# The near mask of the conv block issued by ScalarE's queue instead of SyncE's

### What does this kernel compute?

```python
x = x + tanh(g_xattn[0]) * conv_block(ctx, ctx, layernorm(x), ssm_kernel, D, 8)
x = x + tanh(g_ffn[0])   * ternary_ffn(layernorm(x), w1, w3, w2)
x = x + tanh(g_xattn[1]) * cross_attention(layernorm(x), ctx, Wq, Wk, Wv)
x = x + tanh(g_ffn[1])   * moe(layernorm(x), gate_w, gate_b, shared and 16 routed experts)

# conv_block, for each of 16 heads of 8 channels
kv  = einsum('bhil,bhjl->bijhl', k, v)
y   = irfft(rfft(kv) * rfft(ssm_kernel))[..., :L]      # causal convolution along l
out = y + kv * D
out = einsum('bijhl,bhil->bjhl', out, q)               # q is the normed x
```

### Which lines change?

The load of the near mask is issued by ScalarE, as its first instruction ahead of its table load. It is taken out of SyncE's list, whose later loads move up by one place. Its semaphore and its reader are the same.

```diff
             sp.dma_start(pk[:, 0:PK_FIRST], pack[:, 0:PK_FIRST]).then_inc(s_x, 16)
             sp.dma_start(ctx, ctx_in).then_inc(s_ctx, 16)
-            sp.dma_start(near_s, near_in).then_inc(s_near, 16)
             sp.dma_start(far_s, far_in).then_inc(s_far, 16)
             sp.dma_start(pk[:, PK_FIRST:], pack[:, PK_FIRST:]).then_inc(s_pack, 16)
             load_ternary(0, 0)
@@
         @block.scalar
         def _(act):
+            act.dma_start(near_s, near_in).then_inc(s_near, 16)
             nc.scalar.preload_act_table_set("silu_and_others")
             act.wait_ge(s_x, 16)
             act.wait_ge(s_ctx, 16)
```

### What does the profiler show before the change?

The page is one execution under the profiler, slowest core; times in us unless marked ns, Lnnn a source line. Parts: engine busy times, 40 slices in busy tenths (PEclk is TensorE's granted clock), DMA queues, the critical chain, the costliest instruction groups (busy, mean ns, idle before and its releaser), DMA issues.

```text
span 79.3 us, 1548 instructions; the slowest of 8 cores (78.1 to 79.3 us)
## 1 busy us (share of the span) xinstructions
PE 69.2 (87%) x569; PEld 58.9 (74%) x569; DVE 49.9 (63%) x143; ACT 35.7 (45%) x81; POOL 15.8 (20%) x36
## 2 busy tenths in 40 slices
PE   4964848989998899975899999999999999999960
PEld 4964734756996698854654877899898999989840
DVE  0266896777759835659368879897959782233020
ACT  6040866405640593556688132556073442726200
POOL 6053000544995906100000110200000000000000
PEclk9999555555599999999999999999999999999999
DMA  0969999999999999999999998999996000000001
GB/s 10 155 180 308 260 304 349 269 361 344 352 325 358 301 312 338 341 338 287 303 333 340 319 374 317 342 342 337 302 315 238 15 0 0 0 0 0 0 0 66
DMA packets 4326, 18.71 MB, mean 236 GB/s; under 512 B 480, under 2 KB 992, under 8 KB 3552
## 3 DMA queue, kind: packets, MB, share of 16 engines
q1 hardware_dynamic: 3312, 13.59, 53.3%
q0 software_dynamic: 1008, 5.05, 21.3%
HBM read 18.50 MB, written 0.13 MB: 235 GB/s over the span
## 4 chain that ended last, share of the span: by engine, by line
PE 73%; DVE 11%; issue 4%; ACT 4%; DMA 3%; POOL 1%; DVEq 0%
PE ps L1068 22%; PE ps L1094 13%; PE ps L856 5%; PE ps L847 5%; PE ps L916 4%; PE ps L979 4%; PE ps L1084 4%; DMA pk<-in_pack 3%; PE ps L942 3%; ACT pexp L508 2%; DVE tern L616 2%; PE ps L993 2%; DVE weighed_s L594 1%; PE ps L964 1%; PE ps L1029 1%
## 5 line engine op out<-in xcount | busy, mean ns | idle before, releaser
L744 DVE TENSOR_TENSOR wlow<-wpair,whigh 128x352 fp32r<-128x352 f32 x28 | 13.2, 518 | 0.0
L1094 PE MATMUL ps<-wpair,gt 128*128 128x256 f32 x44 | 10.8, 379 | 0.0
L1068 PE MATMUL ps<-whigh,xh 128*128 128x352 f32 x28 | 9.8, 351 | 0.0
L1068 PE MATMUL ps<-whigh,xl 128*128 128x352 f32 x28 | 9.0, 323 | 0.0
L839 PE MATMUL ps<-ones 128*128 128x128 f32 x42 | 7.8, 343 | 1.0 <-DVE ones L622 1.0
L1094 PEld LDWEIGHTS ps<-wpair,gt 128*128 128x128 f32 x44 | 8.0, 189 | 0.7
L839 PEld LDWEIGHTS ps<-ones 128*128 128x128 f32 x42 | 7.1, 253 | 1.2 <-DVE ones L622 1.0
L534 ACT ACTIVATE sg<-pr,rs3sq 128x352 f32<-128x352 f32 x8 | 4.7, 590 | 7.2 <-DVE pr L787 7.2
L1068 PE MATMUL ps<-wlow,xh 128*128 128x352 f32 x28 | 6.8, 322 | 0.0
L787 DVE TENSOR_TENSOR pr<-ps,s 128x352 f32<-128x352 f32 x8 | 4.2, 521 | 3.8 <-ACT s L528 2.2
L544 ACT COPY gt<-ps 128x384 f32<-128x384 f32 (+1 forms) x8 | 3.6, 450 | 5.2 <-PE ps L1084 5.1
(11 more groups left out here) (166 smaller groups left out, 135.4 us busy)
## 6 DMA issues: line engine op xcount, KB each, us to landing
wpair<-in_pairs SPq DMA_DIRECT2D x6, 1088.0 KB, 17.3
whigh<-in_pairs POOLq DMA_DIRECT2D x7, 704.0 KB, 10.3
wpair<-in_pairs SPq DMA_DIRECT2D x2, 960.0 KB, 14.3
wf<-in_w SPq DMA_DIRECT2D x4, 341.0 KB, 8.2
wf<-in_w SPq DMA_DIRECT2D x2, 384.0 KB, 11.7
ctxp<-in_wkv SPq DMA_DIRECT2D x1, 640.0 KB, 10.7
wshared<-in_shared SPq DMA_DIRECT2D x1, 608.0 KB, 25.1
near_s<-in_near SPq DMA_DIRECT2D x1, 320.0 KB, 5.0
```

The lines of the kernel that those rows point to most:

```text
L744: nc.vector.tensor_tensor(wlow[c % LBUF][:, up_at(w, k)], wpair[c][:, up_at(w, k)], whigh[c][:, up_at(w, k)].bitcast(F32), ALU.subtract).t ...
L1068: last = nc.tensor.matmul(hbank(c, w)[:, 0:HE if c == SHARED else C2], a, b, start=n == 0, stop=n == len(terms[w]) - 1)
L1094: last = nc.tensor.matmul(moe_acc, a, b, start=c == 0 and n == 0, stop=c == STEPS - 1 and n == len(terms) - 1, skip_group_check=True)
```

### How long did it take before?

| what | value |
|---|---|
| time, median of 3 (lowest to highest) | 81.33 us (80.92 to 82.23) |
| the profiled execution's own time | 81.24 us |
| its span, slowest core (core 4) | 79.3 us (all cores 78.1 to 79.3) |
| granted TensorE clock by core | 0.914 to 0.978 |
| busy share of the span | PE 87%, DVE 63%, ACT 45%, POOL 20% |
| bytes moved, mean rate | 18.71 MB, 236 GB/s |
| chain that ended last | PE 73%, DVE 11%, issue 4%, ACT 4%, DMA 3%, POOL 1% |
| VectorE's waits up to 14 us, core 4 | for x 2.5 us, for the near mask 1.2 us, for a score 0.5 us |

### Faster or slower?

The kernel now needs 1.7% more time.

The kernel with the change takes 82.61 us (median of 6 runs, 82.38 to 83.80) against 81.35 us before (6 runs): ratio 1.0167, 95% interval 1.0122 to 1.0212. It is slower by some 1.3 us. Medians are of all runs and ratios of the undisturbed ones alone, and the profiled execution with the change was a disturbed one of 83.80 us (cores 3 and 6 at 81.9 and 80.9 us, the others at 78.1 to 79.4), so its span isn't set against the span before. On every core x and ctx land later and the scores start later than before; the first product is later on six of the eight.

What follows compares the result with a forecast made beforehand. VectorE's wait for the mask was taken to bound the conv block's start: 0.7 to 0.9 us won less 0.4 for x gives 0.3 to 0.5, of which 0.3 us survives the weights: 81.0 us, range 80.2 to 81.9.

Steps and rivals of the forecast that it cites:

- the cost of sharing for x: At the head of the chain: x's 132 KB take 0.47 us, twice that if queues share evenly, so 0.4 us later.
- rival: At the kernel's start: the mask's larger descriptors go entirely ahead of x and ctx, 1.1 us, leaving 0.4 us lost, 81.8 us.
- The gain: At the conv block's first product: the earlier mask ends VectorE's wait, 0.7 us on core 4, about 0.9 on core 1.
- There is room: In DMA between 3 and 5.3 us: queues move only 29 to 102 GB/s in three slices, so the mask fits.
- The step on the weights: Behind the conv block: part of the 0.3 to 0.5 us gain is lost to weights landing no sooner, leaving 0.3 us.

### Why was the prediction wrong?

The prediction was 81.0 us in a range of 80.2 to 81.9; the kernel took 82.61 and so turned slower by 1.67% where 0.3 us of gain were forecast. The forecast's chain was: the mask, issued earlier, fits into a gap of the DMA traffic and leaves the path, which gains 0.7 to 0.9 us; x, at the head of the chain, shares the DMA engines with it and loses 0.4 us.

- **Main cause.** The mask's 320 KB now move among the bytes of x and ctx, which stand at the head of the chain and have to land before TensorE can form the first scores. In the mean of eight cores x lands 3.58 us after its issue instead of 2.41 and ctx 4.06 instead of 2.66; the scores start 1.23 us later and VectorE's first product 0.78 us later (on the latest core 1.28). With the mask issued from ScalarE at 2.12 us, behind x and ctx, both came back (2.51 and 2.70), though the mask itself was then late and the kernel 2.9% slower than before. With the mask issued first from SyncE and nothing from ScalarE, x landed 1.3 us later than before, and the kernel was 2.1% slower. With an 8 KB load from ScalarE at 0.73 us, and the mask left in SyncE's list, the time was that of before (1.0028).
- **The step that failed: the cost of sharing for x, put at 0.4 us.** It was worked out as if two queues shared by even bytes, so that x waited for 132 KB more. x waited 1.17 us longer. That is what all 320 KB take at 283 GB/s (1.13 us). With the mask issued as four loads of 80 KB one after the other, x was late by 0.32 us, near the 0.28 us that one of them takes. So x waits for about as much as is issued beside it as one load. The single rows in the traces agree: on every core with the change, 93 to 118 of the mask's 128 rows had been moved before the last row of x, which ended at 3.78 us in the mean instead of 2.53.
- **The cost for ctx was left out.** The sum of the prediction followed x alone; ctx stood in its rival only, without a price. ctx lands 1.4 us later, and all keys are built from it; on core 3 TensorE waits for ScalarE's keys until 7.22 us. With the mask issued at 1.02 us, between x and ctx, x was on time and the scores still started at 6.92 us: ctx alone is enough.
- **The gain was put too high.** The first scores were taken to be ready 0.6 us after TensorE starts on them. In the kernel with the change VectorE waits for them, and it begins 0.8 to 1.3 us after that start. In the kernel before, where the first product of core 4 begins at 6.97 us and its scores start at 5.62, the late mask then cost some 0.5 us at most, not 0.7.
- **"There is room" was a misreading.** The slices of 29 to 102 GB/s lay behind x and ctx and ahead of the mask's bytes. The mask did fill them, but from its issue on it also moved among x and ctx: on core 4 the slice from 2.25 to 3.0 us, in which 283 GB/s of x and ctx moved before, now has 150 GB/s, and the last row of x is moved only behind most of the mask's rows.
- **The other side was named, with too small a price.** The forecast's rival, all 320 KB ahead of x for 1.1 us, is what was measured for x. Setting it against a gain of 0.7 us gave 81.8; with ctx and a smaller gain it is 82.6.
- **From the first product to the time.** The mean first product is 0.78 us later and the latest one 1.28 us (8.49 instead of 7.21). In the other five runs of the kernel with the change the mean span of a core is 79.6 us and that of the slowest core 80.7; in five later runs of the kernel before they are 78.6 and 79.6. So a core loses 1.0 us in the mean and the slowest one 1.2, near the 1.26 us of the medians. On cores where TensorE runs at the 1.2 GHz level through nearly the whole conv block (on core 6 by the spacing of its matmuls, shown at the end), the way from the first product to the end is the same in both kernels: 72.4 us on core 4 before (6.97 to 79.33) and 72.4 us on cores 5, 6 and 7 with the change (7.04 to 79.39, 8.49 to 80.92, 6.88 to 79.27). There a later first product comes out whole at the end.
- **The step on the weights holds for early cores alone.** The forecast had part of any shift lost to weights that land no sooner. In the kernel before the four cores that reach the first expert's matmuls earliest (1, 2, 3 and 7, at 46.4 to 47.0 us) take 31.7 to 32.4 us from there to the end, and VectorE waits 1.3 to 2.3 us there for weights; with the change every core takes 31.0 us. None has that cushion left, so none wins back a part of its delay there.

The Trainium skill, page "DMA: Bandwidth & Descriptors", section "Issuing engines are not separate DMA queues", says that loads from the scalar, sync and gpsimd engines all run on the same 16 DMA engines and interleave there. The landings agree: a load on ScalarE's queue held back x on SyncE's by 1.17 us. The same page, section "Queues, rings and completion order", has each DMA engine take whole packets from its queues in turn, and a completion count that lands only behind earlier writes of every queue of that engine. Either could make x wait for a whole neighbouring load. The traces speak for the turns: x's last row itself is moved 1.25 us later, and its landing follows that row by 0.5 us in the mean, against 0.6 before, so the completion count isn't what is late.

TensorE's clock has a part in the mean, but it isn't shown that the change brings it about. From the first product to the last matmul on the products (L856) cores 3 and 2 of the kernel before take 7.3 and 7.6 us, with a granted clock of 1.00 up to 17 us; on the cores at the 1.2 GHz level from about 8 us on it is 10.0 us in both kernels. The mean of the eight cores is 8.8 us before and 9.5 us with the change. The windows of core 3 with the change (stretch and length in us, busy us and count of PE, PEld, DVE, ACT and POOL, granted clock, DMA share, GB/s):

```profile
core 3: us, PE busy (x) PEld busy (x) DVE busy (x) ACT busy (x) POOL busy (x), PEclk, DMA share, GB/s
5.00:8.00 3.00, 1.04 (x25) 0.81 (x26) 1.71 (x7) 1.35 (x4) 1.43 (x2) 1.00 0.98 260
8.00:13.00 5.00, 3.15 (x48) 2.68 (x40) 4.45 (x9) 4.03 (x12) 0.29 (x4) 0.56 0.98 288
13.00:17.00 4.00, 3.72 (x50) 2.38 (x54) 2.82 (x9) 0.68 (x2) 1.12 (x1) 0.50 1.03 346
17.00:24.00 7.00, 6.48 (x40) 5.56 (x32) 4.52 (x16) 3.02 (x8) 4.82 (x9) 0.50 0.99 337
```

The same core was granted 1.00 from 5 to 17 us in the kernel before. Here TensorE stood idle for 1.96 us before the scores, and from 8.6 us on its clock is at the 1.2 GHz level through 24 us. But core 4 of the kernel before, idle for only 0.61 us, was granted 0.50 from 8 to 17 us, too. The level differs from core to core in every kernel, and in the kernel that only adds an 8 KB load, which takes the time of before, the mean from the first product to the last matmul on the products is 9.5 us as well. So on the late cores the clock adds nothing to the loss; what it adds in the mean isn't isolated. In the profiled executions the mean core is 0.78 us late at the first product, 1.5 us at the end of that stretch and 0.7 us at the end of the kernel, since before the early cores waited for weights there. Core 3 with the change also has a second stretch at that level, the 55 near 40 us in the PEclk row of its page; its way from the first product to the end is 73.9 us instead of 72.4.

### What carries over to other kernels?

A load on a second queue isn't beside the first queue's loads but among them. Here loads of 130 KB that were issued with a 320 KB load, or up to 0.4 us behind it, landed 0.9 to 2.0 us later than else, on whichever queue the large one stood, where its bytes alone take 1.1 us; a load issued 0.3 us ahead of it lost 0.13 us. Before a load is moved earlier, look at which loads at the head of the chain are then in flight, all of them and not only the first, and ask which of them is the largest. Here x and ctx together are 260 KB and the mask 320 KB, and the mask is the one that is needed last.

### What did the runs show that was not expected?

- ScalarE's queue issues a load written behind a table load while that runs: the mask at 0.76 us, the table load from 0.73 to 2.01. To delay the issue, a wait was needed.
- 0.3 us decide who pays. With the mask issued at 0.73 us x was late by 1.17 us and ctx by 1.4 us; at 1.02 us x was late by 0.13 us and ctx by 2.0 us; at 2.12 us neither was late, and the mask took 6.50 us to land instead of 4.64.
- Four small loads land later than one large one: issued as quarters from 0.73 us on, the mask was complete at about 9.1 us in the mean, where VectorE's add begins; in one piece, issued at 0.73 us, it landed at 4.7 us. The last quarter is issued 1.4 us after the first; the rest of the delay is on the way.
- A granted clock of 1.00 in a row can be wrong. Core 6 of the kernel after, its windows row and its matmuls of 384 columns in the same stretch:

```profile
17.00:24.00 7.00, 6.48 (x48) 5.39 (x40) 4.96 (x16) 2.80 (x8) 4.83 (x8) 1.00 1.00 332
```

```profile
22.06 0.53 PE L916 MATMUL ps<-tern,xh 128*128 128x384 f32 x1
...
22.38 0.53 PE L916 MATMUL ps<-tern,xl 128*128 128x384 f32 x1
...
22.70 0.53 PE L916 MATMUL ps<-below,xh 128*128 128x384 f32 x1
```

The row says 1.00, but the matmuls start 0.32 us apart. That is one for each 384 columns at 1.2 GHz; at the full level they start 0.17 us apart (core 1 of the kernel before). The trace of this core has no clock event before 23.3 us, and the row then shows the full clock. The Trainium skill, page "TensorE: Matmul & The Clock Gate", section "Seeing it yourself", warns that the clock events in a trace have been seen to be unreliable and should be cross-checked; here they are missing, and the spacing of the matmuls is the check.
